# Attention in a routed block: the causal mask as Pool selections on the probabilities in place of TensorE mask products

## What was changed

The fixed order of the two 64-token blocks within each tile is exchanged when the normalised tokens are copied out of PSUM, and exchanged back when the attention's output is. In that order the masked region of a diagonal tile is one triangle (the part of `mask_qk` that the two 64 by 64 fills made is gone). The mask products on TensorE ahead of the scores go; instead Pool sets the masked probabilities to zero after the exponentials, in two selections of 128 x 512 elements for each group of heads, and `weigh_values` waits for these. Pool's splits are cut into pieces between the selections, and the second half of a key split goes to the next iteration.

```diff
-            def mask(m, sign, open_, shut):
-                step(g.memset(m[:, :], 0.0))
-                step(g.affine_select(out=m[:, 0:P], in_=m[:, 0:P], compare_op=ALU.is_ge, fill=BIG, base=0,
-                                     pattern=[[-sign, P]], channel_multiplier=sign))
-                step(g.memset(m[open_[0], open_[1]], 0.0))
-                step(g.memset(m[shut[0], shut[1]], BIG))
...
+            def split_first(src, part, n, c, use):
+                pool.wait_ge(a_free, use + 1)
+                g.tensor_copy(part[:, 0, :], src[:, :]).then_inc(split_step, 1)
+                pool.wait_ge(split_step, 6 * (n - 1) + c + 1)
+                g.tensor_tensor(rest[:, :], src[:, :], part[:, 0, :], ALU.subtract).then_inc(split_step, 1)
+
+            def split_rest(part, n, c, part_sem):
+                pool.wait_ge(split_step, 6 * (n - 1) + c + 2)
+                g.tensor_copy(part[:, 1, :], rest[:, :]).then_inc(split_step, 1)
+                pool.wait_ge(split_step, 6 * (n - 1) + c + 3)
+                g.tensor_tensor(part[:, 2, :], rest[:, :], part[:, 1, :], ALU.subtract).then_inc(part_sem, 1)
...
+            def mask_probs(b, g4):
+
+                pool.wait_ge(st_free, 12 * b + 3 * g4 + 2)
+                heads = slice(4 * (g4 % 2), 4 * (g4 % 2) + 4)
+                for k, some in ((2, prob1[:, heads, P:SEQ]), (3, prob0[:, heads, :])):
+                    pool.wait_ge(st_free, 12 * b + 3 * g4 + k)
+                    g.affine_select(out=some, in_=some, compare_op=ALU.is_ge, fill=0.0, base=0,
+                                    pattern=[[0, 4], [1, P]], channel_multiplier=-1).then_inc(pr_masked, 1)
...
                 def iteration(i, v):
                     b, n, u, r, has = stages(i, v)
+                    if has["main"]:
+                        mask_probs(b, 0)
                     if has["a"]:
-                        pair(n + 2, 64 * (i + 1), 1 - r) if r == 0 else pair(n + 2, 64 * (i + 2), 1 - r)
+                        add_bias(n + 2)
+                    if has["parts"]:
+                        split_rest(k_part, n + 2, 3, k_split)
+                    if has["main"]:
+                        mask_probs(b, 1)
+                    if has["a"]:
+                        split_q_first(n + 2, 64 * (i + 1 + r), 1 - r)
+                    if has["main"]:
+                        mask_probs(b, 2)
+                    if has["a"]:
+                        split_rest(q_part, n + 2, 0, q_split)
+                    if has["main"]:
+                        mask_probs(b, 3)
+                    if has["a"]:
+                        split_k_first(n + 2)
...
-                s_.copy(xnT[:, r, :], BA[:, :]).then_inc(a_free, 1)
+                dst = xnT[:, r, :].rearrange("p (k e t) -> p k e t", e=2, t=BLK)
+                src = BA[:, :].rearrange("p (k e t) -> p k e t", e=2, t=BLK)
+                for e in range(2):
+                    ins = s_.copy(dst[:, :, 1 - e, :], src[:, :, e, :])
+                ins.then_inc(a_free, 1)
...
-                        s_.activation(attT[:, :], BB[:, 0:SEQ], ACT.Identity, bias=bv_s[:, 0:1],
-                                      scale=1.0).then_inc(b_free, 1)
+                        dst = attT[:, :].rearrange("p (k e t) -> p k e t", e=2, t=BLK)
+                        src = BB[:, 0:SEQ].rearrange("p (k e t) -> p k e t", e=2, t=BLK)
+                        for e in range(2):
+                            ins = s_.activation(dst[:, :, 1 - e, :], src[:, :, e, :], ACT.Identity, bias=bv_s[:, 0:1],
+                                                scale=1.0)
+                        ins.then_inc(b_free, 1)
...
                 if k < 2:
-                    both = dst[:, :].rearrange("p (h q) -> p h q", h=2)
-                    t_.matmul(both[:, :, P:SEQ], identb[:, :], mask_kq[:, 0:2 * P].rearrange("p (h q) -> p h q", h=2),
-                              start=True, stop=False, skip_group_check=True)
                     for j in range(2):
                         h = 4 * g + 2 * k + j
-                        ins = t_.matmul(both[:, j, :], k_stack[r][0:KROWS, u, h, P:SEQ],
-                                        q_stack[r][0:KROWS, u, h, :], start=False, stop=(j == 1),
-                                        skip_group_check=True)
+                        ins = t_.matmul(dst[:, j * SEQ:(j + 1) * SEQ], k_stack[r][0:KROWS, u, h, P:SEQ],
+                                        q_stack[r][0:KROWS, u, h, :], start=True, stop=True)
                 else:
-                    t_.matmul(dst[:, :], identb[:, :], mask_kq[:, :], start=True, stop=False, skip_group_check=True)
                     for j in range(4):
                         h = 4 * g + j
                         ins = t_.matmul(dst[:, j * P:(j + 1) * P], k_stack[r][0:KROWS, u, h, 0:P],
-                                        q_stack[r][0:KROWS, u, h, 0:P], start=False, stop=(j == 3),
-                                        skip_group_check=True)
+                                        q_stack[r][0:KROWS, u, h, 0:P], start=True, stop=True)
                 ins.then_inc(st_full, 1)
 
             def weigh_values(b, g, u):
 
-                pe.wait_ge(st_free, 12 * b + 3 * g + 3)
+                pe.wait_ge(pr_masked, 8 * b + 2 * g + 2)
```

More of the change, by code:

```diff
@@ L77, in macaron @@
         mask_qk = sb("mask_qk", [P, 2 * P])
-        mask_kq = sb("mask_kq", [P, 4 * P], BF16)
         group_no = sb("group_no", [P, NT, GROUPS])
@@ L236, in macaron @@
         st_free = sem("probs_ready")
+        pr_masked = sem("probs_masked")
         pv_done = sem("pv_done")
@@ L535, in more_constants, with query_mask @@
                 g.memset(slot_f[:, :], 0.0).then_inc(const_done, 1)
-            def mask(m, sign, open_, shut):
-                step(g.memset(m[:, :], 0.0))
-                step(g.affine_select(out=m[:, 0:P], in_=m[:, 0:P], compare_op=ALU.is_ge, fill=BIG, base=0,
-                                     pattern=[[-sign, P]], channel_multiplier=sign))
-                step(g.memset(m[open_[0], open_[1]], 0.0))
-                step(g.memset(m[shut[0], shut[1]], BIG))
-            def mask_copies():
-                for k in range(1, 4):
-                    step(g.tensor_copy(mask_kq[:, k * P:(k + 1) * P], mask_kq[:, 0:P]))
+            def query_mask():
+                step(g.memset(mask_qk[:, :], 0.0))
+                step(g.affine_select(out=mask_qk[:, 0:P], in_=mask_qk[:, 0:P], compare_op=ALU.is_ge, fill=BIG, base=0,
+                                     pattern=[[-1, P]], channel_multiplier=1))
             def fill_sources(q):
@@ L570, in body @@
                                     ALU.subtract).then_inc(r_xn[1], 1)
-                low, high = slice(0, BLK), slice(BLK, P)
                 for i in range(NT // 8):
@@ L578, in router @@
                     if i == 1:
-                        mask(mask_qk, 1, (low, high), (high, low))
+                        query_mask()
                     if i == 2:
[L581 to L584, removed]
                         fill_sources(2 * i + 2)
@@ L630, in ffn, with add_bias @@
                         body(i, u)
[L632 to L643, removed]
+            def add_bias(n):
                 pool.wait_ge(ln1_done, n + 1)
@@ L647, in pair @@
                                 bo_s[:, :].unsqueeze(1).to_broadcast([P, 4, C]), ALU.add).then_inc(bo_added, 1)
-                if out_before is None:
-                    return
+            def split_first(src, part, n, c, use):
[3 more added lines that the diff above has]
+                g.tensor_tensor(rest[:, :], src[:, :], part[:, 0, :], ALU.subtract).then_inc(split_step, 1)
@@ L650, in pair, with split_q_first @@
+            def split_rest(part, n, c, part_sem):
[3 more added lines that the diff above has]
+                g.tensor_tensor(part[:, 2, :], rest[:, :], part[:, 1, :], ALU.subtract).then_inc(part_sem, 1)
+            def split_q_first(n, out_before, r_before):
                 pool.wait_ge(part_out[r_before], out_before)
-                wait_apart(pool, a_free, use_q(n) + 1)
@@ L652, in pair, with split_k_first @@
-                split(qf, q_part, n, 0, q_split)
+                wait(pool, k_split, n)
+                split_first(qf, q_part, n, 0, use_q(n))
+            def split_k_first(n):
                 pool.wait_ge(q_split, n + 1)
-                wait_apart(pool, a_free, use_k(n) + 1)
-                split(kf, k_part, n, 3, k_split)
+                split_first(kf, k_part, n, 3, use_k(n))
+            def mask_probs(b, g4):
[5 more added lines that the diff above has]
+                                    pattern=[[0, 4], [1, P]], channel_multiplier=-1).then_inc(pr_masked, 1)
@@ L657, in attention @@
             def attention():
                 pool.wait_ge(w_in, 16 * N_WEIGHTS)
-                pair(0, None, 0)
-                pair(1, 64, 0)
+                add_bias(0)
+                add_bias(1)
+                split_q_first(1, 64, 0)
+                split_rest(q_part, 1, 0, q_split)
```

(4 more changed lines are left out.)

## What the kernel has to compute

```python
def _chunk_mask(T, cs):                       # T = 256, cs = 64
    idx = jnp.arange(T)
    blk = idx // cs * cs
    qb = blk[:, None]
    kb = blk[None, :]
    masked = (qb >= kb) & (idx[None, :] - idx[:, None] - 2 * (kb - qb) >= 1)
    return masked
...
scores = jnp.einsum('bqhd,bkhd->bhqk', q, k) * attn_scale[0]
scores = jnp.where(mask[None, None], -jnp.inf, scores)
attn = jax.nn.softmax(scores, axis=-1)
out = jnp.einsum('bhqk,bkhd->bqhd', attn, v).reshape(B, T, C)
return out @ Wo.T + bo
```

## Baseline

| | |
|---|---|
| median of 3 runs | 1124.84 us (1121.67 to 1127.6) |
| profiled execution: its own time | 1126.06 us |
| profiled execution: its span | 1124.3 us |
| granted TensorE clock, mean over the span | 0.948 |
| busy over the span: TensorE, VectorE, ScalarE, Pool | 952.1, 813.0, 514.3, 448.9 us |
| busy from 500 to 650 us, in the attention: the same engines | 139.40, 132.65, 92.87, 40.28 us |

### Its profile

The page is one execution under the profiler, slowest core; times in us unless marked ns, Lnnn a source line. Parts: engine busy times, 40 slices in busy tenths (PEclk is TensorE's granted clock), DMA queues, the critical chain, the costliest instruction groups (busy, mean ns, idle before and its releaser), DMA issues.

```text
span 1124.3 us, 26068 instructions
## 1 busy us (share of the span) xinstructions
PE 952.1 (85%) x8156; PEld 729.3 (65%) x8220; DVE 813.0 (72%) x3995; ACT 514.3 (46%) x1184; POOL 448.9 (40%) x499
## 2 busy tenths in 40 slices
PE   7736999999836899999999999899895389999996
PEld 7625888888614666666666666666663268888884
DVE  5595666666557888988888988888775955556553
ACT  5432333333313565665666555565563323333332
POOL 5045667666430222222222222222000466667662
PEclk9999999999956999999999999999997589999998
DMA  9064111111094333444433333344300611111110
GB/s 274 1 154 109 43 43 48 45 41 46 20 225 128 105 97 97 100 115 115 113 103 99 95 96 93 93 114 115 87 3 1 154 42 44 40 42 48 44 39 15
DMA packets 77994, 92.41 MB, mean 82 GB/s; under 512 B 9412, under 2 KB 68492, under 8 KB 72616
## 3 DMA queue, kind: packets, MB, share of 16 engines
q1 hardware_dynamic: 69160, 73.62, 25.3%
q0 software_dynamic: 8704, 17.13, 5.6%
HBM read 58.88 MB, written 30.22 MB: 79 GB/s over the span
## 4 chain that ended last, share of the span: by engine, by line
PE 62%; DVE 21%; DMA 7%; ACT 4%; issue 4%; SPq 1%; POOL 0%; POOLq 0%; ACTq 0%; DVEq 0%
PE bank L1346 11%; DVE bank L1119 9%; PE bank L1300 6%; PE bank L1302 5%; PE bank L1301 5%; PE bank L1311 5%; DMA q_stack<-negmaxT 4%; PE bank L1438 3%; PE bank L1370 3%; PE bank L1395 3%; DVE k_stack L1000 3%; PE bank L1414 2%; PE bank L1251 2%; PE bank L1421 2%; DVE maxs L1119 2%
## 5 line engine op out<-in xcount | busy, mean ns | idle before, releaser
L1119 DVE CUSTOM_DVE_ANT_0 bank<-bank,mask_qk 128x256 f32<-128x256 f32 (+1 forms) x1024 | 331.0, 389 | 70.2 <-PE bank L1395 47.5
L811 ACT ACTIVATE prob<-bank 128x512 f32<-128x512 f32 x384 | 220.7, 601 | 88.8 <-PE bank L1414 70.8
L1085 DVE SCALAR_TENSOR_TENSOR ffn_space<-ffn_space,prob,bank 128x256 f32<-128x256 f32 x272 | 118.6, 477 | 145.7 <-ACT ffn_space L742 142.2
L738 ACT COPY ffn_space<-bank 128x256 f32<-128x256 f32 x272 | 88.0, 375 | 250.0 <-PE bank L1311 250.0
L608 POOL DMA_INDIRECT prob<-token_rows,ids x136 | 140.0, 1029 | 48.0 <-issue 44.6
L1346 PE MATMUL bank<-down_s,ffn_space 128*128 x1088 | 153.8, 284 | 1.3 <-ACT ffn_space L738 1.3
L1346 PEld LDWEIGHTS bank<-down_s,ffn_space 128*128 128x128 f32 x1088 | 131.9, 191 | 24.5 <-issue 22.4
L1119 DVE DVE_READ_ACCUMULATOR2_ANT maxs<- 128x1 f32 x1024 | 142.1, 139 | 0.0
L1395 PE MATMUL bank<-k_stack,q_stack 96*128 96x256 bf16 x512 | 96.1, 280 | 10.4 <-DMA k_stack<-qk_parts 9.3
L1414 PE MATMUL bank<-q_stack,k_stack 98*128 98x256 bf16 x512 | 98.7, 274 | 0.0
L742 ACT ACTIVATE ffn_space<-bank 128x512 f32<-128x512 f32 x136 | 83.7, 615 | 28.2 <-PE bank L1302 28.2
(11 more groups left out here) (187 smaller groups left out, 1976.9 us busy)
## 6 DMA issues: line engine op xcount, KB each, us to landing
q_stack<-qk_parts SPq DMA_DIRECT2D x32, 576.0 KB
k_stack<-qk_parts SPq DMA_DIRECT2D x96, 192.0 KB
qk_parts<-ffn_space SPq DMA_DIRECT2D x64, 192.0 KB, 2.5
token_rows<-rows SPq DMA_DIRECT2D x16, 528.0 KB, 8.7
rows<-x SPq DMA_DIRECT2D x8, 520.0 KB, 7.2
rows<-in_x SPq DMA_DIRECT2D x8, 512.0 KB, 7.1
prob<-token_rows,ids POOLq DMA_INDIRECT x136, 2.6
x<-norm_space,ids POOLq DMA_INDIRECT x68, 2.3
```

Source lines behind the costliest of these rows:

```text
L738: s_.copy(hidT[:, 1 - w, cols], HT[1 - w][:, cols]).then_inc(f_hTs, 1)
L811: s_.activation(dst, src[:, :], ACT.Exp).then_inc(st_free, 1)
L1085: ins = v_.scalar_tensor_tensor(hid[:, w, h], silu[:, w, h], slot_rows[:, u, W0 + e:W0 + e + 1], UP[w][:, h], ALU.mult, ALU.mult)
L1119: ins = v_.tensor_tensor_reduce(src[:, j * keys:(j + 1) * keys], src[:, j * keys:(j + 1) * keys], mask_qk[:, 0:keys], 1.0, LEAST, ALU.add, ...
```

## Forecast, written ahead of the run

No single engine was taken to bound the kernel: TensorE's chain led the even element, VectorE's maxima the odd one. 1125 us, less 21 saved, plus 5 for Pool holding VectorE, gave 1109 us, range 1091 to 1133 us.

## On the chip

New time over old: 1.0308, so slower.

The changed kernel takes 1159.78 us as the median of 4 runs (1153.75 to 1163.23), the kernel before on the same chip 1124.43 us: a ratio of 1.0308, 95% interval 1.0259 to 1.0357. It is 3.1% slower. The profiled execution has a span of 1151.9 us, against 1124.3 us. It is the fastest of the four runs of the changed kernel: its granted TensorE clock is 0.930 over the span, and that of the other three 0.918 to 0.922.

A forecast was written before the change was run, and what follows sets the result against it.

The forecast's parts named there:

- The saving from the mask products: TensorE's chain, even element only: dropping the mask products saves 1.3 us, 21 us over 16 turns; odd element gains nothing.
- the score banks: TensorE, even element: waiting for ScalarE to free a score bank eats about 0.11 us of each group's saving.
- That Pool holds VectorE: VectorE's small operations: a busier Pool delays them 0.2 to 0.3 us more an element, about 5 us kept in the end.
- The cost of a selection: Pool, eight selections of 512 elements an element: estimated 0.61 us each, 4.9 us an element.
- The late products with the values: Products after Pool's selections: issued about 2 us after their exponentials, leaving room, except the last group with almost none.
- The strongest case for a slower kernel: Selections behind splits cost 1 us, holding products and VectorE 1 us net an element: about 1145 us; slower over 0.5%: 0.20.

## Looking back

### Why the prediction was wrong

The main cause of the 35 us: Pool's selections, with a bias addition put right behind the first two of each element pair, hold VectorE's centring of the residual rows. In the chain of the even element two centring instructions take 1.88 us where they took 0.47 us, in all 13 turns between 382 and 820 us, and in 7 of these turns the odd element's pair takes 1.20 us where it takes 0.38 us unheld. TensorE waits up to 1.8 us for the maxima behind them, and in 7 of the 13 turns it then runs the query projection at half clock.

Four kernels show this. With the centring in a form that Pool doesn't hold, all else as in the changed kernel, it took 1124.93 us and not 1159.78 us. With only the bias addition moved behind the second pair of selections it took 1129.3 us. With 16 extra products in each even element, whose output nobody reads and which keep TensorE's clock up, it took 1145.83 us. With the selections left out it took 1120.98 us. So the selections cost 39 us in all: up to about 14 us of it went with the clock's fall, and 25 us were there with the clock kept up. Less the 4 us that the rest of the change gained, this is the 35 us measured; the split between the two follows from the runs and not from the rows of the chain.

- **The forecast** was 1109 us, between 1091 and 1133 us, with faster by over 0.5% as the likeliest. The kernel took 1159.78 us. The direction and the size were wrong.
- **The saving from the mask products** was put at 1.3 us in each even element and 21 us in all. This step failed. With the selections left out, so that Pool did no more than before, the kernel took 1120.98 us, 4 us under the 1125.14 us of before, and the turn that was read took 30.93 us and not 31.24 us. These 4 us are net of what the block exchange on ScalarE and the cut-up splits cost, which no run shows alone. The prediction took the chain of waits, which ran through TensorE there, as if the next engine were far behind. When TensorE was relieved, the stretch up to the query projection became only 0.16 us shorter, set now by VectorE's maxima, and the one from there to the copy of the maxima 0.05 us, set in part by ScalarE's evacuation and exponentials. It reckoned only with the score banks, 0.11 us a group.
- **That Pool holds VectorE** was named as a mechanism but sized at 0.2 to 0.3 us an element and 5 us in all. This step failed too: Pool's holding cost 1.41 us in each even element's chain, 0.82 us more in about half of the odd ones, and the fall of the clock behind it; putting the centring into the unheld form took 35 us away. It was read from the scaling of the maxima, which was already held before (692 ns in the mean, 0.19 us in the chain). That instruction went down to 288 ns, since the splits moved away from it. The ones that paid were the copy (163 to 441 ns) and the centring (279 to 763 ns), which hadn't been held at all, because Pool was idle at their moment. The prediction looked at how much Pool would do, not at which VectorE instructions its new place in time would meet.
- **TensorE's clock** was left out. It was 0.99 over the attention before, and 0.94 after. A wait of 1.8 us opened at a place where TensorE had not waited before, and in 7 of 13 turns the query projection, 2 us after it, took 1.76 to 2.01 us and not 1.07 us. Up to about 14 us of the loss went with it.
- **The cost of a selection** was right: estimated 0.61 us, measured 0.64 us. **The late products with the values** didn't matter: TensorE's products with the values waited for Pool's selections 0.6 us in all, and with the centring alone changed, and Pool's selections left as they were, the time was back at 1124.93 us.
- **The strongest case for a slower kernel**, 1145 us, named VectorE's small operations held, but by selections that take 1 us and wait behind splits. They took 0.64 us, close to the estimate; what cost the time was the moment at which they ran.

So the path failed as well as the size: the loss came through two instructions that the prediction didn't name. That the kernel ended beyond even its slower case is no near miss of that case.

The Trainium skill, page "SBUF — State Buffer", section "Who interferes with whom", says that a copy or a tensor_scalar between SBUF operands can use a port pair that Pool uses too, that whichever comes first keeps it for its whole instruction, and that a tensor_scalar which also writes out its accumulator does not use it. The traces agree: 0.73 us in the plain form and 0.34 us in the accumulating one, means over 400 to 850 us, beside the same Pool work. The Trainium skill, page "TensorE: Matmul & The Clock Gate", section "What's actually happening", says that the clock gate follows how busy the engine has been. The kernel with the 16 extra products agrees: the clock went from 0.94 to 0.98 though VectorE's centring stayed at 703 ns.

What stays open: the kernel with the accumulating form is 4 us above the one with no selections (1124.93 against 1120.98 us). The copy, still 371 ns in the mean against 165 ns, and the normalisation for a later pair, 440 against 341 ns, are still held in it and are of the size to account for it, but neither was changed alone. Nor does a run show why the clock fell in some turns and not in others behind the same wait.

### What to carry to other kernels

Before work goes to Pool, list VectorE's copies and tensor_scalars from SBUF to SBUF near the place in time, and not Pool's free share: where such an instruction stands on the chain, each one waited here for a whole Pool instruction, and Pool's order or VectorE's form (an accumulating one) took 30 to 35 us of that away. A saving on the engine that the chain names is worth only its lead over the next engine; read that lead (here 0.05 to 0.16 us in two stretches of a turn) ahead of counting the removed instructions. And a wait of under 2 us on TensorE can cost more than itself: behind one of up to 1.8 us the clock fell in 7 of 13 turns, and up to about 14 us of 1160 us went with it.

### What the hardware showed that was not expected

- Pool and VectorE handed over instruction by instruction. Three VectorE instructions in a row were released one each by the ends of three Pool instructions that ran back to back, so that 0.63 us of VectorE work (one copy at 0.16 us, two centrings in 0.47 us) took 2.24 us of the chain (0.36 + 1.88). The longest single centring took 1323 ns, about one bias addition (1.26 us).
- The accumulating form costs little: a centring took 0.33 us and the pair 0.52 us of the chain, against 0.38 to 0.47 us for two plain ones that weren't held.
- 16 products whose output nobody reads, of 256 columns each, in every even element made the kernel about 14 us faster.
